# Product of h with W2 as seven quarter products, with the sums of W2 kept in DRAM

**Profile.** One profiled execution on the slowest core, in us unless ns is written; L12 is line 12 of the kernel. 1 busy time (PEld: TensorE's weight loads), 2 busy tenths in 40 slices (PEclk: granted clock), 3 DMA queues, 4 the chain that ended last, 5 costly groups with the idle time before them and its releaser, 6 DMA issues.

```text
span 777.8 us, 11006 instructions
## 1 busy us (share of the span) xinstructions
PE 719.9 (93%) x4182; PEld 399.0 (51%) x4182; DVE 320.8 (41%) x720; ACT 306.2 (39%) x606; POOL 108.0 (14%) x136
## 2 busy tenths in 40 slices
PE   3487789999799999999999999999899999999997
PEld 2466565555345555556444444454455577444443
DVE  7487552334551111334120001007777658942222
ACT  5466562664457565566331134111233244100000
POOL 1259850000000000000000000006600010300000
PEclk9797868999899999999999999999999999999999
DMA  4400002253441322042100122007111031011111
GB/s 141 192 4 4 4 3 86 83 164 102 119 144 60 104 69 87 3 147 97 32 18 27 54 82 82 15 0 265 48 42 43 2 126 47 1 55 54 55 55 48
DMA packets 20269, 53.75 MB, mean 69 GB/s; under 512 B 4151, under 2 KB 6967, under 8 KB 20208
## 3 DMA queue, kind: packets, MB, share of 16 engines
q1 hardware_dynamic: 18256, 46.40, 18.4%
q0 software_dynamic: 1952, 6.49, 2.2%
HBM read 47.52 MB, written 5.12 MB: 68 GB/s over the span
## 4 chain that ended last, share of the span: by engine, by line
PE 69%; DVE 11%; ACT 7%; DMA 6%; issue 4%; POOL 2%; SPq 0%; POOLq 0%; ACTq 0%; DVEq 0%
PE psum L1679 20%; PE psum L1656 18%; PE psum L1769 11%; PE psum L1707 8%; DMA stage<-in_W 4%; PE psum L1532 4%; PE psum L1453 2%; PE psum L1492 2%; DVE arena L840 2%; ACT junk L1256 2%; ACT arena L1138 2%; DVE arena L992 2%; DMA arena<-arena 1%; ACT arena L1253 1%; PE psum L1699 1%
## 5 line engine op out<-in xcount | busy, mean ns | idle before, releaser
L1679 PE MATMUL psum<-arena 128*128 128x512 f16 (+1 forms) x720 | 155.9, 379 | 0.0
L1656 PE MATMUL psum<-arena 128*128 128x417 f16 (+3 forms) x864 | 154.6, 340 | 1.3 <-DVE arena L861 1.3
L1656 PEld LDWEIGHTS psum<-arena 128*128 128x128 f16 (+1 forms) x864 | 85.9, 100 | 69.3 <-DVE arena L861 2.2
L1679 PEld LDWEIGHTS psum<-arena 128*128 128x128 f16 (+1 forms) x720 | 72.3, 101 | 82.6
L1769 PE MATMUL psum<-arena 128*128 128x512 f16 (+1 forms) x480 | 106.5, 382 | 0.7 <-DVE arena L1009 0.7
L1453 PE MATMUL psum<-adj,arena 128*128 128x417 f16 (+3 forms) x480 | 91.6, 352 | 4.5 <-DVE val L855 4.5
L1707 PE MATMUL psum<-arena,adj 128*128 128x512 f16 (+3 forms) x400 | 88.4, 381 | 0.0
L1769 PEld LDWEIGHTS psum<-arena 128*128 128x128 f16 (+1 forms) x480 | 48.5, 101 | 57.1 <-issue 2.2
L1453 PEld LDWEIGHTS psum<-adj,arena 128*128 128x128 f16 (+1 forms) x480 | 47.7, 100 | 45.7 <-issue 5.6
L918 DVE TENSOR_TENSOR arena<-val,arena 128x512 f16<-128x512 f32 (+1 forms) x20 | 13.9, 693 | 127.6 <-ACT arena L1334 127.6
L580 POOL TENSOR_TENSOR arena<-arena,row_bc 128x1024 f32<-128x1024 f32 (+1 forms) x10 | 23.1, 2338 | 301.5 <-DMA arena<-in_x 301.5
(11 more groups left out here) (247 smaller groups left out, 677.1 us busy)
## 6 DMA issues: line engine op xcount, KB each, us to landing
stage<-in_W SPq DMA_DIRECT2D x32, 384.0 KB, 3.1
stage<-in_W SPq DMA_DIRECT2D x22, 512.0 KB, 3.3
arena<-in_x SPq DMA_DIRECT2D x18, 512.0 KB, 7.2
stage<-in_WT SPq DMA_DIRECT2D x12, 512.0 KB, 3.6
out<-arena POOLq DMA_DIRECT2D x9, 512.0 KB, 2.9
stage<-in_WpdT SPq DMA_DIRECT2D x16, 135.5 KB, 2.3
adj<-in_WT SPq DMA_DIRECT2D x4, 512.0 KB, 3.9
arena<-arena SPq DMA_DIRECT2D x60, 4.0 KB, 1.8
```

What stands on the lines that cost most here:

```text
L1656: ins = T.matmul(bank[3 * (mt % 2) + j][0:m, 0:n], w1_slot[mt][:, wp, k, 0:m], t1T[tp][:, k, n0:n0 + n], start=(k == 0 and q == 0), stop=( ...
L1679: ins = T.matmul(bank[2 * (t % 3) + j][0:m, :], hT[hp][0:K, k, t * P:t * P + m], w2_slot[k][0:K, wp, j * 512:(j + 1) * 512], start=(k == 0 ...
```

**Starting point.**

| | before |
|---|---|
| time, median of 3 | 778.19 us (777.88 to 779.21) |
| profiled execution: its own time, span | 779.62 us, 777.8 us |
| granted TensorE clock, mean over the span | 0.959 |
| busy: TensorE, its weight load | 719.9 us (93%), 399.0 us (51%) |
| busy: VectorE, ScalarE, GpSimd | 320.8 us (41%), 306.2 us (39%), 108.0 us (14%) |
| chain that ended last | PE 69%, DVE 11%, ACT 7%, DMA 6%, issue 4%, POOL 2% |
| HBM read, written | 47.52 MB, 5.12 MB |

**Reference program.**

```python
def _gcn_conv(x, W, b, src, dst, inv_sqrt_deg, n_nodes):
    h = x @ W
    norm = inv_sqrt_deg[src] * inv_sqrt_deg[dst]
    msg = h[src] * norm[:, None]
    return jax.ops.segment_sum(msg, dst, num_segments=n_nodes) + b
...
h = jax.nn.relu(_gcn_conv(layernorm(x), W1, b1, src, dst, inv_sqrt_deg, n))
x = x + _gcn_conv(h, W2, b2, src, dst, inv_sqrt_deg, n)
# then, with y = layernorm(x):
#   p = l2norm(y @ Wp.T + bp); lw = softmax(p @ l2norm(sim) * scale); top1 = argmax(lw)
#   x = x + y @ W.T + lw[top1] * (y @ Wd[top1].T) @ Wu[top1].T
```

**Modification.** The product of h with W2 is cut into quarters: 640 nodes (1250 padded with zeros to 1280), 768 hidden units (1500 padded to 1536) and 512 columns. Winograd's form of Strassen's method makes it of seven products of quarters (`g` 0 to 6) instead of eight. Four of them take sums of quarters of h (S1 to S4) and four take sums of quarters of W2 (T1 to T4). VectorE makes all of these sums in float32; ScalarE and VectorE split them as before. Those of W2 are made in the h stage (`mix`) and, with one plain quarter, stored to DRAM by GpSimd's queue; each is loaded back when the buffer of the product two before it is free. The sums of h are made per pair of tiles, three pairs in the last three h tiles and three in the first product, S4 later. VectorE adds the products up from PSUM, and the result z is split as before.

```diff
-W2_AT = {7: (0, 1, 2), 8: (3, 4, 5), 9: (6, 7, 8), 10: (9, 10), 11: (11,)}
+SQ2_AT = {-1: range(0, 5), 0: range(5, 9), 1: range(9, 12)}
...
+MIX_AT = {2: 0, 3: 1, 4: 2, 6: 3, 7: 4, 8: 5}
+S_AT = {9: 0, 10: 1, 11: 2}
+SZ_AT = {0: 3, 2: 4, 4: 5}
...
+NZ = 7 * RT
...
+SECOND = ("B11", "B21", "T2", "T3", "T4", "T1", "B22")
+STAGED = ("T1", "T3", "T4", "T2", "B22")
+S_ORDER = [(s, i) for i in range(KT) for s in (1, 3, 2)] + [(4, i) for i in range(KT)]
...
+            even, odd = (buffers[at_buffer[first_mix + 2 * k + j][0]] for j in range(2))
+            if i < 2:
+                return (even, odd)[i][:, 0:NH], t_buf[i][:, k, 0, :], t_buf[i][:, k, 1, :]
+            n0, n1 = ((4 * NH, 5 * NH), (0, D), (D, 2 * D))[i - 2]
+            return (odd[:, NH:D], even, odd)[i - 2], t_out[0][:, n0:n1], t_out[1][:, n0:n1]
...
+            if s in (2, 3):
+                return s_temp[3 - s], s23[k][:, s - 2, 0, :], s23[k][:, s - 2, 1, :]
+            m, c0 = (2 * k, RH) if s == 1 else (2 * k + 1, 0)
+            return s_temp[1 if s == 1 else k % 2], hT[0][:, m, c0:c0 + RH], hT[1][:, m, c0:c0 + RH]
...
+            for k in range(KT):
+                gp.wait_ge(S_["stage_lo"], mixed(k, 4))
+                for h in range(2):
+                    gp.dma_start(t_dram[k, h], t_out[h]).then_inc(S_["t_stored"], 16)
...
+            for g in range(2, 7):
+                q = STAGED.index(SECOND[g]) * NH
+                gp.wait_ge(S_["z_mm"], RT * (g - 1))
+                for h in range(2):
+                    gp.dma_start(t_buf[g % 2][:, :, h, :], t_dram[:, h, :, q:q + NH].rearrange("k p n -> p k n"))\
+                        .then_inc(S_["t_loaded"], 16)
+                gp.wait_ge(S_["t_loaded"], 32 * (g - 1))
+            gp.wait_ge(S_["s_lo"], len(S_ORDER))
...
+            def mix(k):
+
+                even, odd = (loaded(dve, first_mix + 2 * k + j) for j in range(2))
+                left, right = slice(0, NH), slice(NH, D)
+                for i in range(3):
+                    mix_lo(k, i)
+                dve.wait_ge(S_["stage_lo"], mixed(k, 2))
+                link(V.tensor_tensor(even[:, left], even[:, right], even[:, left], ALU.subtract))
+                link(V.tensor_tensor(even[:, right], odd[:, right], even[:, right], ALU.subtract))
+                link(V.tensor_tensor(odd[:, right], odd[:, right], even[:, left], ALU.subtract))
+                V.tensor_tensor(odd[:, left], odd[:, right], odd[:, left], ALU.subtract).then_inc(S_["w2_mixed"], 1)
+                for i in range(3, 5):
+                    mix_lo(k, i)
+
+            def mix_lo(k, i):
+
+                value, hi, lo = mix_places(k, i)
+                dve.wait_ge(S_["stage_hi"], mixed(k, i))
+                V.scalar_tensor_tensor(lo, value, pw[:, W2_:W2_ + 1], hi, ALU.mult, ALU.subtract)\
+                    .then_inc(S_["stage_lo"], 1)
...
+            def sums_of(k):
+
+                a, b = s_temp
+                if k == 0:
+                    dve.wait_ge(S_["h_edge"], 2)
+                elif k == KT - 1:
+                    dve.wait_ge(S_["h_edge"], 4)
+                if k:
+                    dve.wait_ge(S_["s_lo"], s_at(2, k - 1))
+                dve.wait_ge(S_["h_lo"], 3 * (2 * k + 2))
+                link(V.tensor_tensor(a, hT[0][:, 2 * k, RH:2 * RH], hT[1][:, 2 * k, RH:2 * RH], ALU.add))
+                link(V.tensor_tensor(b, hT[0][:, 2 * k + 1, RH:2 * RH], hT[1][:, 2 * k + 1, RH:2 * RH], ALU.add))
+                V.tensor_tensor(b, a, b, ALU.add).then_inc(S_["s_sum"], 1)
+                link(V.tensor_tensor(a, hT[0][:, 2 * k, 0:RH], a, ALU.subtract))
+                V.tensor_tensor(a, a, hT[1][:, 2 * k, 0:RH], ALU.add).then_inc(S_["s_sum"], 1)
+                s_lo(1, k)
+                dve.wait_ge(S_["s_lo"], s_at(1, k))
+                link(V.tensor_tensor(b, b, hT[0][:, 2 * k, 0:RH], ALU.subtract))
+                V.tensor_tensor(b, b, hT[1][:, 2 * k, 0:RH], ALU.subtract).then_inc(S_["s_sum"], 1)
+                s_lo(3, k)
+                s_lo(2, k)
...
+            def last_sum(k):
+
+                v = s_temp[k % 2]
+                dve.wait_ge(S_["s_lo"], s_at(4, k - 2) if k >= 2 else s_at(2, KT - 1))
+                link(V.tensor_tensor(v, hT[0][:, 2 * k + 1, 0:RH], hT[1][:, 2 * k + 1, 0:RH], ALU.add))
+                link(V.tensor_tensor(v, v, s23[k][:, 0, 0, :], ALU.subtract))
+                V.tensor_tensor(v, v, s23[k][:, 0, 1, :], ALU.subtract).then_inc(S_["s_sum"], 1)
...
+            def s_lo(s, k):
+
+                value, hi, lo = s_places(s, k)
+                dve.wait_ge(S_["s_hi"], s_at(s, k))
+                V.tensor_tensor(lo, value, hi, ALU.subtract).then_inc(S_["s_lo"], 1)
...
-                if mt == 6:
+                if mt == 2:
...
                     pow2(slice(W2_, W2_ + 1), link, "w2_scaled")
-                for k in W2_AT.get(mt, ()):
-                    split_lo(n2[k])
...
+                if mt in MIX_AT:
+                    mix(MIX_AT[mt])
...
+                if mt in S_AT:
+                    sums_of(S_AT[mt])
...
+            sums_of(SZ_AT[0])
             norms_ready(4)
...
+            def z_sum(g, r, x, y, op):
+
+                q = conversion(g, r)
+                dve.wait_ge(S_["z_lo"], q - 1)
+                V.tensor_tensor(val[:, q % 2, :], x, y, op).then_inc(S_["z_sum"], 1)
...
+            sums_of(SZ_AT[2])
+            sums_of(SZ_AT[4])
+            for n in range(RT, NZ):
+                g, r = divmod(n, RT)
+                b = bank[BANKS[g][r]]
+                u2, u3 = z_acc[:, 1, r, :], z_acc[:, 1, RT + r, :]
+                if g > 1:
+                    dve.wait_ge(S_["z_mm"], n + 1)
+                if g == 2:
+                    dve.wait_ge(S_["z_kept"], r + 1)
+                    V.tensor_tensor(u2, b, u2, ALU.add).then_inc(S_["z_part"], 1)
+                elif g == 3:
+                    dve.wait_ge(S_["z_part"], r + 1)
+                    V.tensor_tensor(u3, b, u2, ALU.add).then_inc(S_["z_part"], 1)
+                elif g == 4:
+                    dve.wait_ge(S_["z_part"], RT + r + 1)
+                    z_sum(g, r, u3, b, ALU.subtract)
+                elif g == 5:
+                    z_sum(g, r, b, u3, ALU.add)
+                elif g == 6:
+                    z_sum(g, r, b, u2, ALU.add)
+                if n - 1 in S4_AT:
+                    s_lo(4, S4_AT[n - 1])
+                if n in S4_AT:
+                    last_sum(S4_AT[n])
+                if g not in (2, 3):
+                    z_lo(g, r)
...
+            def mix_hi(k):
+
+                for j in range(2):
+                    loaded(act, first_mix + 2 * k + j)
+                for i in range(5):
+                    value, hi, lo = mix_places(k, i)
+                    if i == 2:
+                        act.wait_ge(S_["t_stored"], 32 * k)
+                    if i == 3:
+                        act.wait_ge(S_["w2_mixed"], k + 1)
+                    A(hi, value, ACT.Copy, scale=pw[:, W2_:W2_ + 1]).then_inc(S_["stage_hi"], 1)
+
+            def s_hi(s, k):
+
+                value, hi, lo = s_places(s, k)
+                act.wait_ge(S_["s_sum"], s_at(s, k))
+                if s == 4:
+                    act.wait_ge(S_["z_mm"], 2 * RT)
+                elif k == KT - 1:
+                    act.wait_ge(S_["h_mm"], MT)
+                A(hi, value, ACT.Copy).then_inc(S_["s_hi"], 1)
...
+            s2 = [i for i, l in enumerate(loads) if l[0] == "sq" and l[1] == "W2"]
+            for k in SQ2_AT[-1]:
+                square(s2[k])
             norm(2, T1_, T1_ + 1)
...
+                for k in SQ2_AT.get(mt, ()):
+                    square(s2[k])
+                if mt == 1:
                     act.wait_ge(S_["stage_sq"], squares[s2[-1] + 1])
                     add_up(W2_, w2_ss).then_inc(S_["norm_in"], 1)
                     noted("norm_in", 3)
-                if mt == 6:
+                if mt == 2:
                     norm(3, W2_, W2_ + 1)
                     act.wait_ge(S_["w2_scaled"], 1)
-                for k in W2_AT.get(mt, ()):
-                    act.wait_ge(S_["h_mm"], k)
-                    split_hi(n2[k])
+                if mt in MIX_AT:
+                    mix_hi(MIX_AT[mt])
+                if mt in S_AT:
+                    for s in (1, 3, 2):
+                        s_hi(s, S_AT[mt])
+                if mt == MT - 3:
+                    act.wait_ge(S_["t_stored"], 32 * KT)
...
             noted("norm_in", 4)
-            norm(4, H_, H_ + 1)
-            act.wait_ge(S_["z_coef"], 1)
...
-            spd = [i for i, l in enumerate(loads) if l[0] == "sq" and l[1] == "Wpd"]
-            sw = [i for i, l in enumerate(loads) if l[0] == "sq" and l[1] == "W"]
-            for t in range(NT):
-                m = rows(t, N)
-                act.wait_ge(S_["z_mm"], t + 1)
-                if t == 0:
-                    act.wait_ge(S_["h_lo"], 3 * MT)
...
```

(148 more changed lines are left out.)

86 lines of the change are left out of this document (41 added, 45 removed).

**Outcome.** Slower: a run takes 2.2% more time than it did.

The changed kernel takes 795.71 us (793.81 to 796.44) against 778.24 us, a ratio of 1.0219 with a 95% interval of 1.0198 to 1.0239: 17.5 us slower, where 768.5 us was forecast.

A forecast was written before the change was run, and what follows sets the result against it. The prediction took TensorE to bound the kernel: 778.2 - 19.4 (fewer matmuls) + 9 (wait for h's norm) + 3 (lateness) - 2 (end of stage) = 768.8 us. It predicted 768.5 us, range 760 to 777.

The forecast's parts named there:

- 90 matmuls fewer, 19.4 us off the path: Product of h with W2 on TensorE: 630 matmuls of 512 columns for 720, 0.216 us each, saving 19.4 us.
- The one wait I can read from the code is the small matmul for h's norm: Start of the seven products: TensorE's only foreseen new wait, now 3.9 us into the stage, where 15.6 us stood ahead.
- 9 us for h's norm and 3 us of lateness: First row tile: TensorE stands about 9 us for a 12.8 us chain, plus 3 us as ScalarE and VectorE run late.
- The later sums fit behind the products: Seven products: sums of h after the wait for h's norm fit behind TensorE's products; no time was added for them.
- 2 us back at the end of the stage: Last tile, half the columns: VectorE's chain starts about 1 us earlier, shortening the 3.36 us wait before the first transpose.
- The rival, loads of the staged sums too slow for one product's 19.4 us: Five 1.57 MB loads at 60 GB/s take 26.2 us each, bringing 803 us; chance of any slower result 0.07.

**Why the prediction was wrong.**

The main cause: in the changed kernel TensorE waits for ScalarE. ScalarE works in order, and from 225 to 415 us it waits for TensorE only 3.7 us, where before it waited 32 us for its h tiles alone. Twelve squares of W2 with their loads, six mixes (a pair of W2's row blocks subtracted by VectorE and split) and three groups of sums of h stand in its row between the conversions of h, and TensorE stands 10.9 us for W2's norm, 15.7 us for h's norm and 5.1 us for PSUM banks that ScalarE has not read yet. That is 31.7 us of new waiting for 19.4 us of matmuls saved; lower clock beside and behind the waits adds some 6 us, and the stages behind the product give 4.3 us back. ScalarE is not full meanwhile: in a stretch of 13 us with a mix it works 8.9 us; the rest of its row is waiting, in order, for loads and for VectorE.

Shown by runs: with h's norm added up ahead of the last sums and its matmul two row tiles later, the changed kernel took 787.6 us, 8.1 us less. With ten of twelve squares of W2 and their loads left out as well, 772.0 us, 15.6 us less again. The kernel before with nothing but W2's squares and norm drawn forward took 797.4 us, as slow as the whole change. Moving W2's norm matmul later without lightening ScalarE won nothing (799.4 us; 788.3 us with both norms moved), since an h tile with a mix takes ScalarE 16.7 us and TensorE 12.85 us. With both norms moved and the subtractions inside the mixes left out, 765.6 us. These two leave out work that the product needs; of the runs that keep all of it the fastest took 787.6 us, and none came under the kernel before (778 to 779 us). So the place of a norm matmul is the cause only for h's norm; in the h stage it is the length of ScalarE's row, and the norm is where it shows first.

Point by point:

- **90 matmuls fewer, 19.4 us off the path: right.** The matmuls still take 0.216 us each, and 35 row tiles at 3.89 us make 136 us; the product took 154 us because 15.7 us of waiting and some 1.6 us of lower clock lie in it.
- **"The one wait I can read from the code is the small matmul for h's norm": the step that failed.** The sum counted on one wait of TensorE, for h's norm, and had nothing for the h stage itself; of the 27 us between the forecast of 768.8 and the 795.7 measured, 20.9 lie there. The diff moves W2's norm matmul too, from the seventh h tile to the third, with twelve squares ahead of it that each need a load of up to 512 KB through two staging buffers; before, they came two to a tile. ScalarE waited 13.4 us for these loads, and the last square ended at 272.6 us, 10.4 us after TensorE had done the third tile. This cost 10.9 us, 3.1 us for a bank one tile earlier, and 2.5 us of clock. Behind the mixes TensorE waited 2.0 us more for a bank, and its last h tile took 14.7 us, not 12.85, with a granted clock of 0.87 from 372 to 385 us.
- **9 us for h's norm and 3 us of lateness: the mechanism right, the lateness too small.** The wait was 15.7 us. From the conversion of the last h tile to the last split took 12.8 us, as forecast (conversion 5.5 us for about 5, eight passes 6.6 us for 6.9), but ScalarE began that conversion 6.4 us after TensorE had done the tile, not 3. The lateness comes from the mixes: from one conversion to the next took ScalarE 19.6 us with the last mix between, and 12.8 us with sums of h between, against 12.85 us on TensorE, so the last tiles give nothing back. With both norms moved and the subtractions left out of the mixes it began 0.3 us after TensorE.
- **The later sums fit behind the products: they did, but behind a wait of 15.7 us.** With h's norm moved and that wait down to 2.6 us, one of 3.5 us came for a copy that ScalarE makes after the sums.
- **2 us back at the end of the stage, from a shorter wait ahead of the first transpose: the mechanism right, the size half of what came.** The stages behind the product took 4.3 us less. VectorE's chain started about a microsecond earlier, two of the four slow passes in it ran ahead of GpSimd's additions where all four had taken 1.7 to 2.3 us beside them, the wait of 3.36 us ahead of the first transpose went whole, and the transposes took 1.04 us where they had taken 1.97 behind the wait.
- **The rival, loads of the staged sums too slow for one product's 19.4 us, did not happen.** A load of 768 KB landed in 6.5 us (median), two of them to a product, and TensorE waits for none. The result came out slower by another way.

What stays open: the shares are not independent. Squares and mixes both lengthen the same row, and what the product takes with both made lighter was not tried. Nor were the squares and their loads taken apart, or ScalarE's wait for the subtractions and VectorE's work on them. The 1.8 us ahead of the h stage were not looked into; the start of that stage lies between 215.8 and 218.6 us in the variants of the changed kernel.

The Trainium skill, TensorE: Matmul & The Clock Gate, section "Architectural detail: the array is 16× 32×32, not 1× 128×128", says that ScalarE and VectorE take their instructions strictly first in, first out. The trace of the changed kernel agrees: ScalarE's sum for h's norm begins at 414.66 us, behind three splits that wait for VectorE, though the last square it adds up was done at 407.53 us.

**What to carry to other kernels.**

A change that takes work off the engine at the bound and gives it to the others has to be summed for them too, tile by tile and with their own waits: here a tile with a mix cost TensorE 12.85 us and ScalarE 16.7 us, of which 6.7 us were waits for a load and for VectorE. For every semaphore that the bounding engine waits for, list what stands ahead of the signal in the other engine's order after the change; a diff that moves a wait earlier (tile 7 to tile 3) is as much a change as new work. And when a stall shows at one wait, look whether the engine that it waits for has any slack behind it before moving the wait: if not, the stall only moves.

**What the runs showed of the hardware.**

TensorE's clock falls in such waits, and the wait costs more than its length. Changed kernel, the end of the wait for h's norm and what follows, windows (stretch: us, PE busy, PEld, DVE, ACT, POOL, then the granted clock, DMA share, GB/s):
```profile
408.00:415.00 7.00, 0.00 (x0) 0.00 (x0) 6.76 (x10) 2.46 (x6) 0.00 (x0) 0.50 0.00 0
415.00:418.00 3.00, 2.98 (x9) 1.33 (x10) 2.90 (x4) 0.62 (x2) 0.00 (x0) 0.50 0.00 0
418.00:421.00 3.00, 3.00 (x14) 1.36 (x13) 2.93 (x5) 1.47 (x2) 0.00 (x0) 0.89 0.01 3
```
After 15.7 us without a matmul the first microseconds run at 0.50, the lower level of 1.2 GHz, and then at 2.4 GHz again. The 468 matmuls from there took 102.73 us, where 468 at 0.216 us make 101.1 us: 1.6 us. Behind the wait for W2's norm 576 matmuls took 105.23 us instead of 102.77 us: 2.5 us. The Trainium skill, TensorE: Matmul & The Clock Gate, section "What's actually happening", has the same two levels, set by how busy the array was; the trace agrees, with 0.50 at the end of the wait and in the first microseconds behind it.
